# Adjacency rows loaded in quarters between the transposing DMAs, in a graph attention layer

## The diff under test

Every adjacency tile is loaded as four DMAs of 128 x 1024 float32 (512 KB), each with its own semaphore, and VectorE waits for the quarter that it is about to scale. In the main loop the load of quarter q of tile j + 4 is issued just before the transposing DMA of quarter q of tile j + 1; before, the 2 MB load stood ahead of all four. In the first stage tiles 2 and 3 are loaded quarter by quarter, each when its group of x has been transposed, and tiles 0 and 1 as four DMAs at their old places. The store of a result is no longer followed by an unconditional wait for it: the wait stands in the load of the residual, which comes right behind it, and a single wait for all stores stands at the end.

```diff
-        adj_loaded = [sem(f"adj_loaded{b}") for b in range(ABUFS)]
+        adj_loaded = [[sem(f"adj_loaded{b}_{q}") for q in range(PAIRS)] for b in range(ABUFS)]
...
+            def load_adj(i, j, q):
+
+                row = (UNROLL * i + j) * P
+                sp.dma_start(prob[:, j % ABUFS, q * PAIR:(q + 1) * PAIR],
+                             adj[bass.ds(row, P), q * PAIR:(q + 1) * PAIR]).then_inc(adj_loaded[j % ABUFS][q], 16)
...
                 if g == 3:
-                    sp.dma_start(prob[:, 0, :], adj_tiles[0]).then_inc(adj_loaded[0], 16)
-            sp.dma_start(prob[:, 1, :], adj_tiles[1]).then_inc(adj_loaded[1], 16)
+                    for q in range(PAIRS):
+                        load_adj(0, 0, q)
+            for q in range(PAIRS):
+                load_adj(0, 1, q)
...
-            for b in (2, 3):
-
-                sp.wait_ge(ht_full, (b - 1) * GROUPS // 2)
-                sp.dma_start(prob[:, b, :], adj_tiles[b]).then_inc(adj_loaded[b], 16)
+            for g in range(GROUPS):
+
+                sp.wait_ge(ht_full, g + 1)
+                load_adj(0, 2 + g // PAIRS, g % PAIRS)
...
             def tile_turn(i, j, last):
-                if not last:
-                    load_adj(i, j + ABUFS)
-                if there(j + 1, last):
-                    for q in range(PAIRS):
+                for q in range(PAIRS):
+                    if not last:
+                        load_adj(i, j + ABUFS, q)
+                    if there(j + 1, last):
                         transpose_pair(i, j + 1, q)
-                t = UNROLL * i + j
-                await_count(out_ready, lin(i, UNROLL, j + 1))
-                sp.dma_start(out[bass.ds(t * P, P), :], x_out[:, j % 2, :]).then_inc(stored, 16)
-
-                await_count(stored, lin(i, 16 * UNROLL, 16 * (j + 1)))
+                store_tile(i, j)
                 if there(j + 2, last):
-                    sp.dma_start(x_out[:, j % 2, :], x[bass.ds((t + 2) * P, P), :]
-                                 ).then_inc(res_loaded[j % 2], 16)
+                    load_residual(i, j + 2)
 
             main_turns(sp, tile_turn)
+            sp.wait_ge(stored, 16 * TILES)
...
             def scale_pair(i, j, q):
 
+                dve.wait_ge(adj_loaded[j % ABUFS][q], lin(i, 16, 16 * (j // ABUFS + 1)))
                 if q == 0:
-                    dve.wait_ge(adj_loaded[j % ABUFS], lin(i, 16, 16 * (j // ABUFS + 1)))
                     start = LOWEST
```

More of the change, by code:

```diff
@@ L213, in transpose_pair, with store_tile, load_residual @@
                                        parts[:, q].rearrange("p h m -> p (h m)")).then_inc(turned[q], 16)
-            def load_adj(i, j):
+            def store_tile(i, j):
+                await_count(out_ready, lin(i, UNROLL, j + 1))
                 row = (UNROLL * i + j) * P
-                sp.dma_start(prob[:, j % ABUFS, :], adj[bass.ds(row, P), :]).then_inc(adj_loaded[j % ABUFS], 16)
+                sp.dma_start(out[bass.ds(row, P), :], x_out[:, j % 2, :]).then_inc(stored, 16)
+            def load_residual(i, j):
+                await_count(stored, lin(i, 16 * UNROLL, 16 * (j - 1)))
+                row = (UNROLL * i + j) * P
+                sp.dma_start(x_out[:, j % 2, :], x[bass.ds(row, P), :]).then_inc(res_loaded[j % 2], 16)
             for q in range(PAIRS):
```

## The computation

```python
h = jnp.maximum(_layernorm(x, axis=-1), 0.0)      # x: (4096, 256)
HQ = h @ W_Q;  HK = h @ W_K                       # W: (256, 256)
scale = 1.0 / jnp.sqrt(256)
scores = jnp.einsum('nd,md->nm', HQ, HK)          # (4096, 4096)
scores = scores * adj * scale
attn = jax.nn.softmax(scores, axis=1)
out = x + attn @ (h @ W_V)
```

## Baseline

| what | before |
|---|---|
| time, median of 3 runs | 746.89 us (746.38 to 748.01) |
| the profiled execution: its time, its span | 747.37 us, 745.6 us |
| TensorE matmul busy | 723.2 us, 97% |
| VectorE busy | 407.5 us, 55% |
| ScalarE busy | 351.7 us, 47% |
| granted TensorE clock, mean | 0.997 |
| share of the DMA engines, 100 to 400 us | 0.84 |
| adjacency loads: number, size, issue to landing | 32, 2048 KB, 7.9 us |
| transposing DMAs: number, issue to landing | 128, 4.5 us |

### Profiler output for the unedited kernel

The page is one execution under the profiler, slowest core; times in us unless marked ns, Lnnn a source line. Parts: engine busy times, 40 slices in busy tenths (PEclk is TensorE's granted clock), DMA queues, the critical chain, the costliest instruction groups (busy, mean ns, idle before and its releaser), DMA issues.

```text
span 745.6 us, 11541 instructions
## 1 busy us (share of the span) xinstructions
PE 723.2 (97%) x4240; PEld 403.2 (54%) x4240; DVE 407.5 (55%) x700; ACT 351.7 (47%) x511; POOL 1.4 (0%) x9
## 2 busy tenths in 40 slices
PE   3899999999999999999999999999999999999996
PEld 2675555555555555555555555555555555555553
DVE  5776555546555455555455545555555465555543
ACT  4677554333555533345554333455543335555342
POOL 0000000000000000000000000000000000000000
PEclk9999999999999999999999999999999999999999
DMA  9616989888888788887988787888877788885457
GB/s 314 238 69 170 241 202 214 208 171 213 219 224 221 208 210 189 184 219 209 234 209 208 201 187 196 220 213 231 212 211 191 177 209 220 223 222 116 83 118 125
DMA packets 285120, 147.82 MB, mean 198 GB/s; under 512 B 267952, under 2 KB 281008, under 8 KB 281008
## 3 DMA queue, kind: packets, MB, share of 16 engines
q1 hardware_dynamic: 284560, 147.09, 78.9%
q10 hardware_dynamic: 544, 0.52, 0.3%
HBM read 76.28 MB, written 4.19 MB: 108 GB/s over the span
## 4 chain that ended last, share of the span: by engine, by line
PE 91%; DVE 4%; ACT 3%; DMA 2%; issue 0%; DVEq 0%; ACTq 0%
PE ps_s L324 43%; PE ps_o L340 29%; PE ps_o L342 15%; PE ps_g L306 3%; PE ps_o L296 1%; DVE v_hl L538 1%; DMA parts_t<-parts 1%; DVE ht_lo L531 1%; DMA prob<-in_x_dram 1%; DVE bn L511 1%; ACT prob L400 1%; ACT prob L472 1%; ACT ht_hi L412 1%; PE ps_s L269 1%; DVE prob L564 0%; ACT parts L480 0%
## 5 line engine op out<-in xcount | busy, mean ns | idle before, releaser
L340 PE MATMUL ps_o<-v_hl,parts_t 128*128 128x512 f16 x1024 | 346.0, 379 | 2.5 <-DMA parts_t<-parts 2.5
L342 PE MATMUL ps_o<-v_hl,parts_t 128*128 128x256 f16 x1024 | 279.1, 273 | 0.0
L570 DVE TENSOR_TENSOR parts<-prob,parts 128x1024 f16<-128x1024 f32 x128 | 156.8, 1225 | 158.3 <-ACT parts L480 158.3
L564 DVE CUSTOM_DVE_ANT_0 prob<-ps_s,prob,p_max 128x1024 f32<-128x1024 f32 x96 | 123.0, 1282 | 145.5 <-PE ps_s L324 145.5
L324 PE MATMUL ps_s<-ht_hi,g_hi 128*128 128x512 f16 x512 | 194.1, 379 | 1.1 <-DVE ht_lo L531 1.1
L324 PE MATMUL ps_s<-ht_lo,g_hi 128*128 128x512 f16 x512 | 194.0, 379 | 0.0
L324 PE MATMUL ps_s<-ht_hi,g_lo 128*128 128x512 f16 x512 | 194.0, 379 | 0.0
L466 ACT ACTIVATE exp_bias<-p_max,neg_exp_scale 128x1 f32<-128x1 f32 x32 | 9.4, 294 | 347.1 <-DVE p_max L564 347.1
L340 PEld LDWEIGHTS ps_o<-v_hl,parts_t 128*128 128x128 f16 x1024 | 100.2, 98 | 120.4 <-DMA parts_t<-parts 3.3
L472 ACT ACTIVATE prob<-prob,exp_bias,exp_scale 128x1024 f32<-128x1024 f32 x128 | 158.7, 1240 | 1.1
L480 ACT CAST parts<-prob 128x1024 f16<-128x1024 f32 x128 | 133.8, 1045 | 6.2
(11 more groups left out here) (71 smaller groups left out, 275.0 us busy)
## 6 DMA issues: line engine op xcount, KB each, us to landing
prob<-in_adj_dram SPq DMA_DIRECT2D x32, 2048.0 KB, 7.9
prob<-in_x_dram SPq DMA_DIRECT2D x8, 512.0 KB, 11.0
x_out<-in_x_dram SPq DMA_DIRECT2D x32, 128.0 KB, 2.1
out_dram<-x_out SPq DMA_DIRECT2D x32, 128.0 KB, 2.4
parts_t<-parts SPq DMA_TRANSPOSE x128, 4.5
w_in<-in_L_gnn_W_Q_dram ACTq DMA_DIRECT2D x1, 256.0 KB, 5.1
w_in<-in_L_gnn_W_V_dram SPq DMA_DIRECT2D x1, 256.0 KB, 5.9
w_in<-in_L_gnn_W_K_dram ACTq DMA_DIRECT2D x1, 256.0 KB, 6.4
```

The costliest lines, as they stand in the source:

```text
L340: nc.tensor.matmul(ps_o[:, j % 2, :], parts_t[:, q, 0, col, :], v_hl[:, m, :], start=(m == 0), stop=False)
L342: last = nc.tensor.matmul(ps_o[:, j % 2, 0:D], parts_t[:, q, 1, col, :], v_hl[:, m, 0:D], start=False, stop=(m == TILES - 1))
L564: nc.vector.tensor_tensor_reduce(out=v, in0=ps_s[:, q % 2, :], in1=v, scale=1.0, scalar=start, op0=ALU.mult, op1=ALU.max, accum_out=p_max[ ...
L570: nc.vector.tensor_tensor(parts[:, q, 1, :], prob[:, j % ABUFS, q * PAIR:(q + 1) * PAIR], parts[:, q, 0, :], ALU.subtract).then_inc(low_do ...
```

## Timing with the edit

About level: a run takes 0.36% more time than it did.

The changed kernel took 749.32 us (median of 13 runs, 747.88 to 752.35) against 746.97 us (746.38 to 748.01) for the kernel before, timed beside it: a ratio of 1.0036, with a 95% interval of 1.0025 to 1.0046. It is slower by 2.35 us, and its times are spread over 4.5 us where they were spread over 1.6. The profiled execution is one of the faster of these 13, so what made the slower ones lose up to 5.4 us isn't traced.

The account below looks back on a forecast made before the run. The prediction took TensorE to bound the kernel where the change acts, and summed 746.89 us + 0 in the first stage, + 0 in the loop, + 0 in the tail to 746.9 us, range 745.5 to 748.5.

Parts of the forecast that it names:

- TensorE bounds the kernel before: Main loop: TensorE is busy for the whole 300.00 us in both windows of 300 us, at granted clock 1.00.
- the first stage gives nothing: First stage: loads of tiles 2 and 3 start earlier, but nothing on the chain waits for adjacency; + 0.
- the transposes behind a quarter land later: Main loop: three transposes each follow a 512 KB load, about 2 us of transfer, landing up to 2 us later.
- this delay as such is hidden: Main loop: TensorE wants a quarter most of a 21.4 us tile after it is turned, so the delay is hidden.
- the first transpose of a tile would meet little of the load and gain: Main loop: the first transpose, before sharing engines with the 2 MB load, now meets little load; its gain is hidden.
- the term for SyncE: Main loop, SyncE's queue: three more loads per tile at 0.33 us each, 1.0 us in a queue that mostly waits.
- The sum of zero in the loop: Main loop: later landings, the first transpose's gain and SyncE's extra issues together add + 0 to 746.89 us.
- The way to a slower kernel that the prediction named: Main loop: quarter loads delay transposes until TensorE waits, 0.25 us in 28 tiles, 7 us, about 754 us; slower: 0.09.

## Looking back

### Why the prediction was wrong

The measured outcome is a loss of 2.35 us, 0.36%, where no difference was forecast, and its main cause is this: with a 512 KB load ahead of each, all four transposing DMAs of a turn hold SyncE's queue for about 3.8 us, where three of the four held it for about 2.0 us, SyncE's turn grows from TensorE's 21.42 us to 21.82 us, and from about 575 us on TensorE runs out of transposed parts. The trace shows the margin from the landing of a tile's first transposed quarter to its use going from 8.1 us at tile 1 to 0.0 at tile 24 (tiles counted from 0), while from tile 1 to 28 it stayed at 5.9 to 7.6 us before. Three more measurements carry it. With the four loads grouped ahead of the four transposing DMAs, all else of the change kept, the kernel took 747.56 us, 1.0003 of the kernel before. With the loads interleaved but cut to 128 KB it took 747.18 us. And with the interleaving kept, but the stores and residual loads moved to GpSimd except for the last two stores, it took 747.61 us, 1.0002 of before, with three of the four transposing DMAs of a turn still held for 3.7 to 3.8 us.

- That TensorE bounds the kernel before was right: busy 300.00 of 300 us in both windows.
- That the first stage gives nothing was right as far as the times can tell. The new first stage with grouped loads in the loop took 747.56 us, 0.9994 to 1.0013 of before.
- That the transposes behind a quarter land later, by up to 2 us, was right in size (5.8 us from issue to landing against 4.5 us), and that this delay as such is hidden was right as well: with stores and residual loads on GpSimd, they land in 5.7 us and TensorE doesn't wait in the loop.
- That the first transpose of a tile would meet little of the load and gain was wrong: it was held for 3.9 us and landed in 5.9 us, against 4.0 and 6.0 before.
- The step that failed is the term for SyncE: "three more loads per tile at 0.33 us each, 1.0 us in a queue that mostly waits". It priced the issue of the loads and put the longer hold of the transposing DMAs on the queue at nothing. In one turn that hold rose from 9.15 us to 15.63 us, 6.5 us beside the 1.0 us, while the waits that could pay for it were 6.7 us a turn. The trace of before had the sign of it: the transposing DMA behind the 2 MB load was held for 3.94 us, the others for 1.3 to 2.0.
- The sum of zero in the loop failed with it. The delay was judged turn by turn, against a distance between the transpose of a quarter and its use that was taken as most of a tile of 21.4 us. Before, from landing to use it was about 7.0 us for the first quarter of a tile and 9.4 to 13.0 us for the others, and a queue whose turn is longer than that of the engine it feeds falls back every time: 0.40 us in each of 27 turns is 10.7 us, of which the loop could hide all but 2.0 us in the profiled execution. TensorE's waits account for 1.5 us of those 2.0; the other 0.5 us isn't assigned.
- The way to a slower kernel that the prediction named, transposes held up until TensorE waits, is the one that happened, at 2.35 us in place of 7 us, not as 0.25 us in every turn but as a few waits late in the loop.

### What to carry to other kernels

A queue that issues for several others has a budget of its own: add up the time that every DMA holds it in one turn, with the holding measured behind a transfer and not in an empty queue, and set that against the turn of the engine that bounds the kernel. In this kernel, cutting a load and threading it between transposing DMAs smoothed nothing, since each of them was then held by a transfer; grouped, the same pieces held only the first for long and cost nothing. A lag of a few tenths of a microsecond per turn is invisible until the slack is used up, so it is to be looked for in the last turns, in the margin between landing and use, and in the waits of the issuing engine, not in the bounding engine's mean.

### What the runs showed of the hardware that was not expected

- A transposing DMA held the issuing queue for 1.95 us (median) behind a load of 128 KB and for 3.77 us behind one of 512 KB; when the 512 KB loads came from ScalarE's queue, the first two of a turn held it for 5.5 and 7.0 us and the last two for 1.9 and 2.4. How the queue comes to be held is not shown; that it goes with the transfer under way is. The Trainium skill, "DMA: Bandwidth & Descriptors", "Rules for kernel authors", asks for at least 1 MiB in a DMA for the most bandwidth. With the 2 MB load cut into four of 512 KB, all ahead of the transposing DMAs, this kernel took 747.56 us, 1.0003 of before, so the smaller pieces cost nothing that shows at TensorE's pace.
- The busy share of the DMA engines was no measure of what was left: 0.84 and 0.81 before, 0.96 and 0.97 after at nearly the same bytes (208 and 201 against 204 and 204 GB/s), and 0.98 and 0.93 with interleaved loads and the stores in the loop on GpSimd, at the time of before.
- A kernel whose last store came from GpSimd ended 8 us after that store was issued, and its stores landed in 4.6 us (2.1 us from SyncE in the changed kernel); moving the last two to SyncE took 6.0 us off the time. What the 8 us consist of isn't shown.
- The kernels in which TensorE runs short of transposed parts scatter more: 747.88 to 752.35 us for the changed one, 751.39 to 762.94 with ScalarE issuing the loads, 746.72 to 757.23 with eight loads a turn, against 746.38 to 748.01 us before and 746.89 to 748.28 us with the stores in the loop on GpSimd. Why is not shown.
